# Quantised rows transposed as bf16 after a second ScalarE pass, token tables joined in memory, and the order of the engines remade, in a vision tower on one core

**Profiler page.** How to read it: one execution, slowest core, us unless ns; L and a number is a source line. 1 busy time by engine, 2 the same in 40 slices (tenths; PEclk the granted TensorE clock), 3 DMA queues, 4 the chain that set the end, 5 groups by cost and what they waited for, 6 DMA issues and landing times.

```text
span 1359.3 us, 38194 instructions
## 1 busy us (share of the span) xinstructions
PE 1312.5 (97%) x13142; PEld 989.3 (73%) x13142; DVE 981.5 (72%) x2318; ACT 901.0 (66%) x1629; POOL 890.1 (65%) x1610
## 2 busy tenths in 40 slices
PE   6689999999999999999999999999999999999888
PEld 5467777777777777777777777777777777777667
DVE  1346777877777787777787777787777778776665
ACT  1235677677777777777767767767777777776564
POOL 5445676776667777677676676677666777766243
PEclk9779999999999999999999999999999999999799
DMA  5412212222212222222212222222221222200000
GB/s 151 108 39 58 57 45 55 73 67 62 64 48 76 57 68 58 62 57 55 75 56 54 63 66 59 53 72 67 63 62 48 75 57 68 55 24 20 4 20 27
DMA packets 141809, 79.64 MB, mean 59 GB/s; under 512 B 52631, under 2 KB 140918, under 8 KB 141526
## 3 DMA queue, kind: packets, MB, share of 16 engines
q1 hardware_dynamic: 140428, 74.42, 21.1%
q10 hardware_dynamic: 1194, 2.79, 0.8%
HBM read 56.48 MB, written 9.73 MB: 49 GB/s over the span
## 4 chain that ended last, share of the span: by engine, by line
PE 92%; SPq 2%; DVE 2%; ACT 1%; issue 1%; DMA 1%; POOL 1%; POOLq 0%; ACTq 0%; DVEq 0%
PE turn L463 15%; PE score L525 12%; PE turn L481 11%; PE turn L547 10%; PE turn L592 7%; PE score L504 5%; PE turn L534 5%; PE turn L491 4%; PE turn L600 4%; PE turn L573 4%; PE turn L556 3%; PE turn L574 2%; PE turn L610 2%; PE turn L445 2%; PE turn L581 2%; PE turn L566 2%
## 5 line engine op out<-in xcount | busy, mean ns | idle before, releaser
L885 DVE TENSOR_REDUCE nmax<-score 99x8 f32<-99x1584 f32 x192 | 347.0, 1808 | 130.7 <-PE score L504 130.7
L704 ACT ACTIVATE prob<-score 99x1584 f32<-99x1584 f32 x192 | 286.5, 1492 | 88.1 <-PE score L525 88.1
L463 PE MATMUL turn<-wlin,xp 128*128 128x192 f32 x1188 | 228.1, 343 | 7.0 <-DMA xp<-in_x 7.0
L463 PEld LDWEIGHTS turn<-wlin,xp 128*128 128x128 f32 x1188 | 198.5, 196 | 18.5 <-POOL onT L1009 5.1
L1034 POOL TENSOR_TENSOR ropec<-qk,rope 128x384 f32<-128x384 f32 x99 | 99.0, 1000 | 161.0 <-ACT qk L680 161.0
L525 PE MATMUL score<-qkT 17*99 17x198 f32 x3072 | 182.1, 352 | 18.3 <-DMA qkT<-nmaxT 11.0
L525 PEld LDWEIGHTS score<-qkT 17*99 17x99 f32 x3072 | 117.8, 163 | 76.6 <-issue 65.2
L481 PE MATMUL turn<-wqkv,xT 96*128 96x384 f32 x396 | 156.2, 518 | 1.9 <-ACT xT L673 1.8
L547 PE MATMUL turn<-prob,vaug 99*32 99x198 f32 x3072 | 151.9, 337 | 0.0
L1064 POOL TENSOR_TENSOR yg<-y,gout 128x512 f32<-128x512 f32 x99 | 125.6, 1268 | 29.8 <-ACT yr L765 18.4
L934 DVE SCALAR_TENSOR_TENSOR ag<-th,turn 128x512 f32<-128x512 f32 x99 | 68.0, 687 | 75.9 <-ACT th L744 75.9
(11 more groups left out here) (97 smaller groups left out, 2663.3 us busy)
## 6 DMA issues: line engine op xcount, KB each, us to landing
xp<-in_x SPq DMA_DIRECT2D x63, 588.0 KB, 4.7
out<-h SPq DMA_DIRECT2D x99, 96.0 KB, 1.9
qkT<-nmaxT SPq DMA_DIRECT2D x192, 3.1 KB
vaug<-vt SPq DMA_DIRECT2D x30, 78.9 KB
bias<-in_added SPq DMA_DIRECT2D x30, 74.2 KB
win<-in_win ACTq DMA_DIRECT2D x1, 768.0 KB
xp<-in_x SPq DMA_DIRECT2D x2, 294.0 KB, 5.4
wlin<-in_wlin ACTq DMA_DIRECT2D x2, 288.0 KB, 4.1
```

The source lines that it names most:

```text
L463: last = pe.matmul(turn[:, k, 0:D], xp[:, c, place:place + TILE], wlin[:, c, :], start=(c == 0), stop=(c == KC - 1))
L704: act.activation(prob[:, :, 4 * g:4 * g + 4, :].rearrange("p t r n -> p r t n"), score[0:TT, :, 0:2 * TOKENS].rearrange("p r (t n) -> p r ...
L885: dve.tensor_reduce(nmax[:, b % 2, :, 4 * g:4 * g + 4].rearrange("p t r -> p r t"), score[0:TT, :, 0:2 * TOKENS].rearrange("p r (t n) -> p ...
```

**Starting point.**

| what | before |
| --- | --- |
| time, median of 3 runs | 1359.68 us (1358.91 to 1360.25) |
| profiled execution, its own time | 1361.1 us |
| span in the profile | 1359.3 us |
| mean granted TensorE clock | 0.974 of full speed |
| TensorE matmuls (PE) busy | 1312.5 us, 97% |
| TensorE weight loads (PEld) busy | 989.3 us, 73% |
| VectorE (DVE) busy | 981.5 us, 72% |
| ScalarE (ACT) busy | 901.0 us, 66% |
| GpSimd (POOL) busy | 890.1 us, 65% |
| chain that ended last | PE 92%, SP queue 2%, DVE 2%, ACT 1% |

**Reference program.**

```python
h = einsum('npd,hd->nph', patches, W_lin) + b_lin          # 196 patches of 768, to 192
h = concatenate([cls_tok, cls_token, h], axis=1)           # 198 tokens an image
def attn(x):
    q, k, v = to_heads(split(x @ w_qkv.T, 3))              # 12 heads of 16
    p = softmax(rope(q * 16 ** -0.5) @ rope(k).T)
    return merge_heads(p @ v) @ w_proj.T + b_proj
def activation_quant(x):
    scale = 127.0 / maximum(max(abs(x), axis=-1), 1e-5)
    return clip(round(x * scale), -128, 127) / scale
def bitlinear(x, w, g):                                    # weight_quant(w): -1, 0 or 1, times a step
    return activation_quant(rmsnorm(x, g)) @ weight_quant(w).T
def ffn(x):
    up, gate = split(bitlinear(x, w_in, g_in), 2)          # 192 to 2 x 512
    return bitlinear(silu(gate) * up, w_out, g_out)        # 512 to 192
h = h + attn(layernorm(h))
out = h + ffn(layernorm(h))
```

**Patch.** The rounding pass writes its f32 row to one buffer, and a second ScalarE pass (`even_x`, `even_y`) takes the constant away and writes the row as bf16 to one of two buffers. These passes have places of their own in ScalarE's order. TensorE transposes the bf16 rows against a bf16 identity into PSUM viewed as bf16, and the copy out of PSUM no longer takes a constant away. At the start six DMAs on ScalarE's queue join the bias, cosine and sine rows, twice over, in one table in device memory; each tile but the first is then served by one load of 128 whole rows, and six tiles may be held instead of four. The tables of steps are changed, the loop ends 7 instead of 9 steps after the last projection begins, and the orders of all five engines are remade; shown are those of TensorE and of ScalarE, and those of VectorE, GpSimd and SyncE are left out.

```diff
-BBUF = 4
+TABS = 6
+TAB = D + 2 * DH
...
-            top.append(max(top[-1] + 1 if top else 0, 2 * (final_tile(b) + 2) + 2))
-        turn.append(top[-1])
+            top.append(max(top[-1] + 1 if top else 0, 2 * (final_tile(b) + 3) + 1))
+        turn.append(top[-1] + 1)
         for g in range(GROUPS):
-            soft.append(max(soft[-1] + 1 if soft else 0, turn[-1] + 2))
-        out.append(soft[-1] + 2)
+            soft.append(max(soft[-1] + 1 if soft else 0, turn[-1] + 1))
+        out.append(soft[-1] + 4)
...
-        steps.append(max(steps[-1] + 1 if steps else 0, (OUT_AT[final_image(i)] + 2) // 2))
+        steps.append(max(steps[-1] + 1 if steps else 0, (OUT_AT[final_image(i)] + 1) // 2))
...
-STEPS = PROJ_AT[-1] + 9
+STEPS = PROJ_AT[-1] + 7
...
+    tab_d = nc.dram_tensor("joined", (2 * TOKENS, TAB), F32, kind="Internal").ap()
...
-        bias = sb("bias", [128, BBUF, D])
-        rope = sb("rope", [128, TBUF, 2, DH])
+        tab = sb("tab", [128, TABS, TAB])
...
-        xr = sb("xr", [128, 2, D])
+        xr = sb("xr", [128, D])
+        xi = sb("xi", [128, 2, D], BF16)
...
-        yr = sb("yr", [128, 2, FF])
+        yr = sb("yr", [128, FF])
+        yi = sb("yi", [128, 2, FF], BF16)
...
+        turnb = turn[:, :, :].bitcast(BF16)
...
-            def load_bias(i):
-                if i >= BBUF:
-                    sp.wait_ge(h_ready, i - BBUF + 1)
+            def load_tab(i):
+                if i >= TABS:
+                    sp.wait_ge(rope_done, i - TABS + 1)
+                at = TILE * i % TOKENS
+                sp.dma_start(tab[:, i % TABS, :], tab_d[at:at + TILE, :]).then_inc(tab_loaded[i % TABS], 16)
...
-            def load_rope(i):
-                if i >= TBUF:
-                    sp.wait_ge(rope_done, i - TBUF + 1)
-                for p, half, at, n in token_runs(i):
-                    for k, table in ((0, cos_d), (1, sin_d)):
-                        sp.dma_start(rope[p:p + n, i % TBUF, k, :], table[at:at + n, half, D:D + DH])\
-                            .then_inc(rope_loaded[i % TBUF], 16)
...
+            load_tab_parts(0)
             load(1)
-            load_bias(0)
+            sp.wait_ge(tables_joined, 16 * 6)
+            for i in range(1, FIRST_TABS):
+                load_tab(i)
             load(2)
-            for i in range(1, BBUF):
-                load_bias(i)
-            load_rope(0)
-            load_rope(1)
             load(XSLOT)
-            for i in range(2, TBUF):
-                load_rope(i)
...
             def transpose_xr(i):
-                pe.wait_ge(xr_ready, i + 1)
+                if i == 0:
+                    pe.wait_ge(ident_ready, 1)
+                pe.wait_ge(xi_ready, i + 1)
                 k = take(("xiT", i), 1, xiT_copied, i + 1)
                 for c in range(2):
-                    last = pe.transpose(turn[0:DC, k, c * TILE:(c + 1) * TILE], xr[:, i % 2, c * DC:(c + 1) * DC],
-                                        ident[:, :])
+                    last = pe.transpose(turnb[0:DC, k, c * TILE:(c + 1) * TILE], xi[:, i % 2, c * DC:(c + 1) * DC],
+                                        identb[:, :])
...
             def transpose_yr(i):
-                pe.wait_ge(yr_ready, i + 1)
+                pe.wait_ge(yi_ready, i + 1)
                 k = take(("yiT", i), 1, yiT_copied, i + 1)
                 for c in range(FC):
-                    last = pe.transpose(turn[:, k, c * TILE:(c + 1) * TILE], yr[:, i % 2, c * 128:(c + 1) * 128],
-                                        ident[:, :])
+                    last = pe.transpose(turnb[:, k, c * TILE:(c + 1) * TILE], yi[:, i % 2, c * 128:(c + 1) * 128],
+                                        identb[:, :])
...
+                for i in tile_at(s):
+                    embed(i)
+                for i in tile_at(s - 1):
+                    transpose_xn(i)
                 for n in at(MAX_AT, 2 * s):
                     max_scores(n)
-                for i in tile_at(s):
-                    embed(i)
+                for n in at(EXP_AT, 2 * s - 3):
+                    weigh_values(n)
+                for i in tile_at(s - 3):
+                    transpose_qk(i)
+                for i in at(PROJ_AT, s):
+                    project_out(i)
+                for b in at(NMAX_AT, 2 * s):
+                    transpose_max(b)
+                for n in at(EXP_AT, 2 * s):
+                    exp_scores(n)
+                for b in at(NMAX_AT, 2 * s + 1):
+                    transpose_max(b)
+                for b in at(OUT_AT, 2 * s + 1):
+                    transpose_o(b)
+                for i in tile_at(s - 2):
+                    project_v(i)
                 for b in at(OUT_AT, 2 * s):
                     transpose_o(b)
-                for i in at(PROJ_AT, s - 7):
-                    ffn_out(i)
-                for b in at(OUT_AT, 2 * s - 1):
-                    transpose_on(b)
-                for i in tile_at(s - 1):
-                    transpose_xn(i)
-                for n in at(EXP_AT, 2 * s):
-                    exp_scores(n)
-                for i in at(PROJ_AT, s):
-                    project_out(i)
-                for i in tile_at(s - 2):
-                    transpose_qk(i)
+                for n in at(EXP_AT, 2 * s - 2):
+                    weigh_values(n)
+                for n in at(MAX_AT, 2 * s + 1):
+                    max_scores(n)
                 if s >= TILES + LATE:
                     keep_busy(s)
                 for i in at(PROJ_AT, s - 1):
                     transpose_xr(i)
-                for n in at(MAX_AT, 2 * s + 1):
-                    max_scores(n)
-                for n in at(EXP_AT, 2 * s - 1):
-                    weigh_values(n)
-                for n in at(EXP_AT, 2 * s):
-                    weigh_values(n)
-                for b in at(NMAX_AT, 2 * s):
-                    transpose_max(b)
+                for b in at(OUT_AT, 2 * s + 1):
+                    transpose_on(b)
                 for i in at(PROJ_AT, s - 5):
                     transpose_yr(i)
+                for b in at(OUT_AT, 2 * s):
+                    transpose_on(b)
+                for i in tile_at(s - 1):
+                    project_qk(i)
                 for i in at(PROJ_AT, s - 1):
                     ffn_in(i)
                 for n in at(EXP_AT, 2 * s + 1):
                     exp_scores(n)
-                for i in tile_at(s - 1):
-                    project_qk(i)
-                for i in tile_at(s - 1):
-                    project_v(i)
-                for b in at(OUT_AT, 2 * s + 1):
-                    transpose_o(b)
-                for b in at(OUT_AT, 2 * s):
-                    transpose_on(b)
-                for b in at(NMAX_AT, 2 * s + 1):
-                    transpose_max(b)
+                for i in at(PROJ_AT, s - 6):
+                    ffn_out(i)
...
-                act.activation(xiT[:, i % TBUF, :, :], turn[0:DC, bank_of["xiT", i], 0:2 * TILE].rearrange("p (c n) -> p c n", c=2),
-                               ACT.Copy, bias=-MAGIC).then_inc(xiT_copied, 1)
+                act.activation(xiT[:, i % TBUF, :, :], turnb[0:DC, bank_of["xiT", i], 0:2 * TILE].rearrange("p (c n) -> p c n", c=2),
+                               ACT.Copy).then_inc(xiT_copied, 1)
...
             def round_x(i):
                 act.wait_ge(qx, 4 * i + 4)
+                if i >= 1:
+                    act.wait_ge(xi_ready, i)
+                act.activation(xr[:, :], u[:, i % TBUF, :], ACT.Copy, scale=sx[:, i % TBUF:i % TBUF + 1],
+                               bias=MAGIC).then_inc(xr_ready, 1)
+
+            def even_x(i):
+                act.wait_ge(xr_ready, i + 1)
                 if i >= 2:
                     act.wait_ge(xiT_ready, i - 1)
-                act.activation(xr[:, i % 2, :], u[:, i % TBUF, :], ACT.Copy, scale=sx[:, i % TBUF:i % TBUF + 1],
-                               bias=MAGIC).then_inc(xr_ready, 1)
+                act.activation(xi[:, i % 2, :], xr[:, :], ACT.Copy, bias=-MAGIC).then_inc(xi_ready, 1)
+
+            def even_y(i):
+                act.wait_ge(yr_ready, i + 1)
+                if i >= 2:
+                    act.wait_ge(yiT_ready, i - 1)
+                act.activation(yi[:, i % 2, :], yr[:, :], ACT.Copy, bias=-MAGIC).then_inc(yi_ready, 1)
 
             def round_y(i):
                 act.wait_ge(qy, 4 * i + 4)
-                if i >= 2:
-                    act.wait_ge(yiT_ready, i - 1)
-                act.activation(yr[:, i % 2, :], yg[:, i % 2, :], ACT.Copy, scale=sy[:, i % TBUF:i % TBUF + 1],
+                if i >= 1:
+                    act.wait_ge(yi_ready, i)
+                act.activation(yr[:, :], yg[:, i % 2, :], ACT.Copy, scale=sy[:, i % TBUF:i % TBUF + 1],
                                bias=MAGIC).then_inc(yr_ready, 1)
 
             def copy_yiT(i):
                 act.wait_ge(yiT_ready, i + 1)
                 if i >= 2:
                     act.wait_ge(ffout_ready, i - 1)
```

(167 more changed lines are left out.)

10 lines of the change are left out of this document (3 added, 7 removed).

**Estimate beforehand.** The prediction took TensorE's instruction stream to bound the middle of the run: 1359.7 us less 35 for the bf16 transposes and 2 at the ends gives about 1323 us, range 1303 to 1352.

**Outcome.** The edit saved 1.3% of the run time.

The changed kernel takes 1341.59 us (median of 4 runs, 1338.46 to 1342.47) against 1359.3 us before: a ratio of 0.9866, 95% interval [0.9847, 0.9886], so about 18 us less. Its profiled execution spans 1340.6 us.

A forecast was written before the change was run, and what follows sets the result against it.

The forecast's parts named there:

- TensorE's stream bounds the middle: From 600 to 1000 us TensorE is busy 399.9 of 400 us, so what an instruction costs it is what counts.
- The new transposes take 59 to 74 us in place of 101.9, which removes 28 to 43 us, taken as 35: On TensorE, 594 transposes become bf16 at 99 to 125 ns each, where f32 ones took 160 or 194 ns.
- All of that lies on the critical path: On TensorE, the whole 28 to 43 us taken off the transposes comes off the kernel's time.
- The added ScalarE passes are hidden: Two more ScalarE passes a tile, at most 115 us, lie beside the path; ScalarE reaches about 1,015 us, 77%.
- The two ends come out even, at 2 us less: At start and end, joined tables may cost a few us, one loop step fewer gives about as much back; 2 us subtracted.
- The other side, 0.5 us of waits in each step: ScalarE's longer round and remade orders make TensorE wait in 99 steps: 50 us against 37 gained, about 1373 us; slower 0.16.

**Why the prediction was right in direction, with a gain twice too large.**

The main cause: the bf16 transposes take 28.2 us out of a stream of TensorE instructions that was full, and the remade order that lets them do so costs 19.4 us at the start and the end, of which the joined tables pay back 7.8 us. The parts of the change put on one by one, by medians: before 1358.2 us; with the joined tables 1350.4; with the remade order as well 1369.8; with the bf16 transposes as well 1341.6 (this one measured beside the kernel before at 1359.3 us). The shares hold for this sequence: with the joined tables taken out of the changed kernel it took 1358.2 us, so there they are worth 16.6 us.

**TensorE's stream bounds the middle.** Right. It was busy 399.9 of 400 us before and 399.2 of 400 us after, and a step fell from 12.643 to 12.329 us as its instructions got cheaper.

The time, 1341.6 us, lay inside the range of 1303 to 1352 us, but the gain was 18 us where 37 were forecast: the transposes gave 28 us where 35 were taken, and the tables and the order together cost 12 us where 2 were to be gained. That it stayed inside is in part luck, as the order's 19.4 us were not foreseen and neither were the 7.8 us that the tables pay back. A change of 1.3% is under the 2% from which a kernel counts as faster here, so the outcome is the same, to which the prediction gave a chance of 0.04.

**The new transposes take 59 to 74 us in place of 101.9, which removes 28 to 43 us, taken as 35.** The size was right, at the lower edge: they took 69.7 us of busy time, and 1369.8 us with f32 transposes against 1341.6 us with bf16 ones is 28.2 us. The line through 192 and 512 columns gave 99 ns for one, which is not how the gain comes about: back to back they start 56 ns apart where f32 transposes start 109 ns apart, and 53 ns less for each of 594 is 31 us, near the 28.2 measured. The Trainium skill, "TensorE: Matmul & The Clock Gate", under "Wait — 56ns, not 53.3ns?", has 55.6 ns from start to start for matmuls of 128 columns at the fast clock; the four bf16 transposes of a tile agree, at 56 ns.

**All of that lies on the critical path.** True only of the new order. With the bf16 transposes alone in the old order the kernel took 1357.1 us, 0.3% less than before, and a step fell by 0.086 us where it falls by 0.287 in the new order. There TensorE had 1.78 us of work between the exponent scores and the next scores, just the time that ScalarE's exponent pass of 1.49 us needs to free the banks; a shorter transpose in that stretch became a wait. The shorter transposes of the gated rows ran into another, for ScalarE's copy of the value products out of the bank of the feed-forward products. From 200 to 1100 us the two made 5.8 and 6.8 us of idle time, 0.18 us a step. What the middle still gained, 7.0 us, was lost in the traced execution behind the last tile, where 6.5 us more went by at a granted clock of 0.83 instead of 0.89; in the four of ten executions with a higher mean clock the kernel took 1346.7 to 1350.3 us. That an instruction stands without idle time before it does not say that shortening it saves time: the slack behind it was zero as well.

**The added ScalarE passes are hidden.** Right. They took 353 and 621 ns, 97 us in all where at most 115 were forecast, and ScalarE came to 72%. In the middle TensorE idled 0.8 of 400 us.

**The two ends come out even, at 2 us less.** This is the step that failed. The joined tables were thought to cost a few us; they saved 7.8, because loads of 64-byte rows no longer stood for up to 5 us each before the first row maxima in SyncE's queue (TensorE's wait for these fell from 11.0 to 1.2 us). One step fewer was thought to shorten the end; it grew (136.0 us before, 144.8 after), because the deeper schedule of the new order leaves more work behind the last tile, 1150 TensorE records against 1046. And the start, with less work in it (1756 records before tile 20 against 1864), took nearly as long as before: tile 20 starts at 234.8 us against 237.1 before and 225.4 with the joined tables in the old order. TensorE waits there, its clock is granted at half rate for 58 us instead of 31 with the joined tables in the old order, and the embedding of a tile takes 3.7 to 4.2 in place of 2.2 us at that rate. With four filler matmuls, which nothing reads, in each of ten early steps the half-rate time fell to 24 us, tile 20 started at 226.4 us and the kernel took 1331.1 us. The Trainium skill, "TensorE: Matmul & The Clock Gate", Part 1, states that the clock follows how busy the array has been; the runs agree, as more matmuls made the start 8.4 us shorter.

**The other side, 0.5 us of waits in each step.** The forecast's other case was that the longer round by ScalarE makes TensorE wait in every step. It did not come. In the old order TensorE did wait for ScalarE (0.18 us a step), but for passes that were there before and not for the added ones. How dear such waits can be showed when the two groups of values products were made one, which emptied the stretch under the exponent pass: 1379.6 us, 38 us more than the changed kernel, with 43.4 us of waits for that pass against 6.1.

By the traces of the kernels with and without the remade order (f32 transposes, joined tables), 11.7 us of its cost lie before tile 20 and 12.9 us behind the last tile, with 2.8 us won between. The part at the start is tied to the clock by the run with filler matmuls. At the end no run tried anything; both kernels already have filler matmuls in the steps behind the last tile. These rows, without and with the remade order, run from the start of tile 98 to the end:

```profile
1211.60:1347.50 135.90, 118.26 (x1047) 91.53 (x1042) 85.63 (x236) 78.10 (x143) 58.28 (x116) 0.89 0.06 18
1220.50:1369.30 148.80, 131.12 (x1151) 95.39 (x1148) 94.34 (x258) 84.81 (x157) 64.13 (x125) 0.87 0.06 18
```

The clocks of 0.89 and 0.87 make 30 and 39 us at half rate. By an estimate from these, 9 us more at half rate cost at most 4.5 of the 12.9 us; the rest goes with the 104 records more and with waits, which no run separates.

**What to carry to other kernels.**

When one engine is full, ask of each instruction that gets shorter what the engine would wait for next at that place: here the same saving was worth 22 us between tiles 20 and 98 in an order with slack under ScalarE's passes and 7 us in one without. Price a deeper pipeline at its two ends, where TensorE idles and its clock falls; a few matmuls of no use in the waits of the start can pay for themselves. Loads of short rows can cost the queue that issues them: joined to one table of whole rows they no longer delayed the small, urgent transfers behind them.

**What the runs showed of the hardware.**

- A kernel got faster by added work: four filler matmuls in each of ten steps made it 10.5 us shorter, and the half-rate time before 200 us fell from 58 to 24 us.
- Three DMAs of 53 or 75 rows of 64 bytes held SyncE's queue for 2.80 to 5.02 us each near 40 us, in a stretch in which the DMA engines were busy 0.44 of the time; behind 68 us, at 0.15 to 0.23, the median of such loads is 0.36 us.
- A change between whole-array matmuls and the narrow ones of scores and values costs TensorE about 0.1 us: in the middle of the changed kernel a value projection is followed by a transpose 163 ns later, and by a narrow product 255 ns later (medians, start to start). The Trainium skill, "TensorEngine Tiling (Array Packing)", under "Key Properties", says that "Changing tiling mode (not just tile) drains the TensorE"; these rows agree with it.
